# Filter windows and filtered outputs issued from the scalar engine's DMA queue in the middle phase

### Which function is being tuned?

```python
x = _layernorm(x + _L0_attn_ref(x, ...), axis=-1)
x = _layernorm(x + _L0_ffn_ref(x, ...), axis=-1)
x = _layernorm(x + _L1_attn_ref(x, ...), axis=-1)
x = _layernorm(x + _L1_ffn_ref(x, ...), axis=-1)
# in _L1_attn_ref, what the middle phase does:
beta = jax.nn.sigmoid(hs @ Wb)
fir = lambda x, w: _causal_dwconv(x.reshape(b, l, H * DV), w.reshape(H * DV, -1)).reshape(b, l, H, DV)
local_short = fir(vh, fir_short_w)     # 5 taps
local_long = fir(vh, fir_long_w)       # 64 taps
# in _delta_chunkwise, for each chunk of 32 tokens:
q = _l2norm(q)
k = _l2norm(k)
kb = k * beta[..., None]
A = jnp.where(tri_lo_strict, kb @ jnp.swapaxes(k, -1, -2), 0.0)
eye = jnp.eye(c, dtype=q.dtype)
inv = jax.scipy.linalg.solve_triangular(eye + A, jnp.broadcast_to(eye, A.shape), lower=True, unit_diagonal=True)
```

### What was edited?

The two stages that load the windows and store the filtered outputs leave SyncE's list of stages and join ScalarE's. They keep their places in the common order, their waits and their semaphores. The closing wait for the stores goes with them. SyncE keeps the loads of q, k and x, and the stores and gathers of the other job.

```diff
         @block.sync
-            def load_window(g):
-
-                if g >= 2:
-                    sp.wait_ge(bank_full[plan.bank(last_out(g - 2), "out")], plan.filled(last_out(g - 2), "out"))
-                sp.dma_start(window[g % 2][SPAN - OUTS:SPAN], v_v[g]).then_inc(window_in[g % 2], 16)
...
-            def store_filtered(g):
...
-            run(order, {"window": load_window, "filtered": store_filtered, "load": load, "scale": store_coef,
+            run(order, {"load": load, "scale": store_coef,
                         "keep": store_below, "gather_set": gather_set, "invert": store_inverse})
-            for n in range(2):
-                sp.wait_ge(filtered_stored[n], 16 * SIDES * K2 * GROUPS // 2)
...
         @block.scalar
         def _(act):
+            def load_window(g):
+
+                if g >= 2:
+                    act.wait_ge(bank_full[plan.bank(last_out(g - 2), "out")], plan.filled(last_out(g - 2), "out"))
+                act.dma_start(window[g % 2][SPAN - OUTS:SPAN], v_v[g]).then_inc(window_in[g % 2], 16)
+                for part in range(PARTS - 1):
+                    late = PARTS - 1 - part
+                    for b in range(batches):
+                        first = b * WINDOWS
+                        act.dma_start(window[g % 2][part * OUTS:(part + 1) * OUTS, first + late:first + WINDOWS],
+                                     v_v[g][:, first:first + WINDOWS - late]).then_inc(window_in[g % 2], 16)
+
+            def store_filtered(g):
+
+                for job in (last_out(g) - 1, last_out(g)):
+                    act.wait_ge(bank_read[plan.bank(job, "out")], plan.read(job, "out"))
+                for side in range(SIDES):
+                    for n, (name, _) in enumerate(KINDS):
+                        first = (side * K2 + n) * OUTS
+                        act.dma_start(filtered_v[name][g, side], out_sb[g % 2][first:first + OUTS])\
+                          .then_inc(filtered_stored[g % 2], 16)
+
...
-            run(order, {"made": take_made(act, copy), "out": take_out(act, copy), "squares": squares_of,
+            run(order, {"window": load_window, "filtered": store_filtered,
+                        "made": take_made(act, copy), "out": take_out(act, copy), "squares": squares_of,
                         "xT": evacuate("xT", xT), "beta": beta, "kT": evacuate("kT", kT)})
+            for n in range(2):
+                act.wait_ge(filtered_stored[n], 16 * SIDES * K2 * GROUPS // 2)
```

### Where does the old version spend its time?

The page is one execution under the profiler, slowest core; times in us unless marked ns, Lnnn a source line. Parts: engine busy times, 40 slices in busy tenths (PEclk is TensorE's granted clock), DMA queues, the critical chain, the costliest instruction groups (busy, mean ns, idle before and its releaser), DMA issues. The chain is left out here.

```text
span 987.3 us, 17535 instructions; the slowest of 8 cores (975.7 to 987.3 us)
## 1 busy us (share of the span) xinstructions
PE 808.6 (82%) x6392; PEld 689.9 (70%) x6392; DVE 585.8 (59%) x1832; ACT 404.3 (41%) x891; POOL 321.2 (33%) x504
## 2 busy tenths in 40 slices
PE   3587999989998885539666069998999999999996
PEld 2476877878787674439555058787888888887875
DVE  0477388686777853633357725669666676665430
ACT  1242353635445443336432012444465366446541
POOL 2022131221222121016440011347545455555640
PEclk9699899999999997667777555789799999999789
DMA  6200001010100100168864777102111111100000
GB/s 161 63 1 1 23 4 51 12 43 12 44 11 33 45 11 32 43 162 177 168 135 81 129 177 227 36 2 79 43 42 41 42 51 42 46 7 17 11 23 11
DMA packets 127588, 57.75 MB, mean 58 GB/s; under 512 B 88784, under 2 KB 126480, under 8 KB 127248
## 3 DMA queue, kind: packets, MB, share of 16 engines
q1 hardware_dynamic: 127504, 56.63, 23.6%
HBM read 38.69 MB, written 17.92 MB: 57 GB/s over the span
## 5 line engine op out<-in xcount | busy, mean ns | idle before, releaser
L409 POOL TENSOR_TENSOR a_shift<-a_mean_var,a_eps 128x2 f32<-128x2 f32 x32 | 6.5, 204 | 297.5 <-DVE a_mean_var L673 297.5
L690 DVE SCALAR_TENSOR_TENSOR a_cv<-a_raw,a_taps,a_cv 128x256 f32<-128x256 f32 x144 | 68.1, 545 | 8.1 <-ACT a_cv L556 7.3
L2314 PE MATMUL c_bank<-c_moe_w,c_moe_hidden 128*128 128x256 f32 x256 | 65.0, 405 | 0.0
L2297 PE MATMUL c_bank<-c_moe_xT,c_moe_w 128*128 128x256 f32 x256 | 61.6, 388 | 0.0
L770 PE MATMUL a_bank<-a_w,a_hidden 128*128 128x256 f32 x256 | 57.4, 382 | 3.1 <-ACT a_hidden L538 3.1
L883 PE MATMUL a_bank<-a_turned,a_w 128*128 128x256 f32 x256 | 57.2, 382 | 1.3 <-ACT a_turned L494 1.3
L1769 POOL TENSOR_TENSOR c_expd<-c_e,c_logit 128x16 f32<-128x16 f32 x16 | 46.4, 2900 | 35.8 <-DVE c_logit L2070 35.8
L770 PEld LDWEIGHTS a_bank<-a_w,a_hidden 128*128 128x128 f32 x256 | 48.0, 190 | 12.3 <-ACT a_hidden L538 6.1
L2314 PEld LDWEIGHTS c_bank<-c_moe_w,c_moe_hidden 128*128 128x128 f32 x256 | 50.6, 203 | 8.0
L1843 ACT ACTIVATE c_u<-c_bank 32x256 f32<-32x256 f32 x64 | 24.0, 374 | 73.6 <-PE c_bank L2210 72.9
L883 PEld LDWEIGHTS a_bank<-a_turned,a_w 128*128 128x128 f32 x256 | 48.3, 191 | 8.1 <-ACT a_turned L494 1.8
(11 more groups left out here) (297 smaller groups left out, 2057.2 us busy)
## 6 DMA issues: line engine op xcount, KB each, us to landing
c_moe_w<-in_moe_w SPq DMA_DIRECT2D x2, 2048.0 KB, 13.8
a_x<-in_x SPq DMA_DIRECT2D x8, 256.0 KB, 4.2
a_w<-in_w SPq DMA_DIRECT2D x2, 1024.0 KB, 10.5
scratch_xb<-a_xb SPq DMA_DIRECT2D x8, 256.0 KB, 2.2
scratch_q<-a_qkv_rows SPq DMA_DIRECT2D x8, 256.0 KB, 2.2
scratch_k<-a_qkv_rows SPq DMA_DIRECT2D x8, 256.0 KB, 2.5
scratch_v<-a_qkv_rows SPq DMA_DIRECT2D x8, 256.0 KB, 2.7
i_qk<-scratch_q SPq DMA_DIRECT2D x16, 128.0 KB, 4.1
```

Source lines behind the costliest of these rows:

```text
L690: ins = dve.scalar_tensor_tensor(cv[s][:, n, c], raw[s][:, n, c, j:j + TOK], taps[:, n, c, j:j + 1], cv[s][:, n, c], ALU.mult, ALU.add)
L2297: ins = pe.matmul(dst[:, n * TOK:(n + 1) * TOK], moe_w1[:, ch, m * P:(m + 1) * P], moe_xT[:, ch], start=(ch == 0), stop=(ch == C - 1))
L2314: ins = pe.matmul(dst[:, t * D:(t + 1) * D], moe_hidden[:, m, t * P:(t + 1) * P], moe_w2[:, m], start=(m == 0 and t == 0), stop=(m == M - ...
```

### What were the times without the change?

| | |
|---|---|
| time, median of 3 executions | 1006.08 us (990.41 to 1008.78) |
| span of the profiled execution, slowest core | 987.3 us (cores 975.7 to 987.3) |
| granted TensorE clock, median of the cores of each die | 0.866 and 0.871 |
| busy over the span: PE, DVE, ACT, POOL | 808.6, 585.8, 404.3, 321.2 us |
| transfers in the window 395 to 590 us | 87357 packets, 25.83 MB, 75513 packets under 512 B |
| window loads, five transfers per group | 512, 248 and 240 KB in total for each kind, 6.1 to 6.2 us to landing |

### What was expected?

The prediction took the middle phase to be bound by when the last tile's lower part is stored, every tile needing ACT. Stops of 34 us less 19, 8 and 2 gave +5 us; it forecast 1010 us, range 990 to 1026.

### Did it help?

New time over old: 1.0204, so slower.

| | before | after |
|---|---|---|
| time, median of 20 executions | 1000.53 us (lowest 983.27) | 1018.33 us (lowest 1001.16) |
| ratio of the undisturbed executions | 1 | 1.0204, 95% interval 1.0168 to 1.0239 |
| span of the profiled execution | 987.3 us | 1017.4 us |
| middle phase, median of the 8 cores | 141.8 us (141.1 to 144.6) | 155.5 us (149.4 to 158.7) |

The change made the kernel about 2% slower, some 20 us. In some executions part of the cores run at a lower granted clock and take longer; the ratios leave these executions out, the medians and the 30 us between the two spans do not. So the length of the middle phase is compared, core by core. It is read from the timelines: from GpSimd's clearing of `i_taps`, its first work in the phase, to its clearing of `c_state`, its first work in the next one.

The account below looks back on a forecast made before the run.

Parts of the forecast that it names:

- the hold-up at issue: On SyncE's queue in the middle phase: with DMA engines 86% busy, transfers held up at issue would move, not go.
- stops of ScalarE: On ACT before the last tile: four window groups about 28 us, first group's four stores 6, about 34 us added.
- its waits that go: On ACT: waits of 8.3 us for x and 10.6 us for a late output store, both, 19 us, should go.
- hidden in its idle time: On ACT's densest stretch, idle for 8 of 25 us: this idle time hides perhaps 8 us of the issues.
- given back at the end: Second set's gather no longer stands behind output stores; DVE's wait of 3.4 us before it shrinks by perhaps 2.
- The stores: On ACT: first group's four output stores add 4 x 1.6 = 6 us; a late store's 10.6 us wait goes.
- The rival named in the prediction: On ACT: no idle time hides issues, second group's stores cost 4.2 us each; +32 us, 1038 us; over 2% slower 15%.

### Why was the prediction wrong?

The forecast was 1010 us, a loss of 0.5% and most likely within 2%; the measured loss is 2.0%, clear of noise. It saw that the hold-up at issue moves from SyncE to ScalarE and stops its copies, and added up 34 us of stops, less 19 of waits that go, less 8 hidden in ScalarE's idle time, less 2 at the end of the phase, so +5. The main cause of the measured outcome is this stop: with the window loads alone on ScalarE the phase took 155.1 us, against 141.8 before and 155.5 with the whole change, and with all transfers left on SyncE and ScalarE only kept busy at the same places for similar times it took 157.8.

The terms, as means over the cores of the two profiles, each core against itself. "On time" are the four cores of the profile after that reached the phase by 424 us, as early as before; the other four ran at a lower granted clock and reached it some 15 us later. All are rounded. The third and the fourth term are what is left between two measured times: stops less waits against the delay of the last tile's kT copy (20.1 us, on time 17.4), and that delay against the length of the phase.

| term, us | predicted | eight cores | four on time |
|---|---|---|---|
| stops of ScalarE | 34 | 38.9 | 36.9 |
| its waits that go | -19 | -17.3 | -18.0 |
| hidden in its idle time | -8 | -1.5 | -1.5 |
| given back at the end | -2 | -8.0 | -7.7 |
| phase | +5 | +12.2 | +9.7 |

- **Stops.** Too small by 5 (3 on time); the eight cores had 36.7 to 42.7 us. Hold-ups of SyncE were taken as the price on ScalarE, but after the change SyncE's tile loads run beside them: on core 3 the first group's four shifted loads took 8.05 us to issue instead of 6.46. With ten window transfers issued at the very start of the phase, beside 21 tile loads, the issues took 28 us.
- **Waits that go.** Right within 2. Before, ScalarE waited 2.8 to 10.4 us for x and 9.4 to 11.2 us for the first late output store; after, neither wait is there.
- **Hidden in ScalarE's idle time.** This step failed most: 8 us were counted, 1.5 were found (from 3.5 us lost to 6.1 hidden on single cores). The idle time of the dense stretch before lay in gaps of 0.2 to 2.1 us in which ScalarE waited, mostly for PE, within the chain of a tile. When ScalarE stops, PE soon stops too (9.07 us for one kT copy), and the same short gaps come again behind the stop: ScalarE's waits for PE before its filter copies were 17.6 and 19.8 us on core 3 before, and 22.1 and 20.5 after.
- **At the end.** Too small by 6. From the last kT copy to the start of the second inversion it took 16.7 to 20.2 us before and 10.6 after. Before, SyncE issued output stores ahead of the gather that this inversion waits for; after, it issues the gather at once. In every kernel where ScalarE had the output stores this stretch took 10.6 us in the median, in every one where SyncE had them 14.5 to 19.1. After the change the second inversion is bound from another side. DVE's first inversion stands in its order behind the sum of squares of the last tile: it began 1.5 us after the last squares, at 102.1 instead of 76.2, and the second followed on every core after 23.7 us of DVE's own work, where 36 us lay between them before. From the first inversion on, the phase then takes a fixed 53.4 us. That bound was not in the prediction.
- **The stores.** That they should be nearly neutral was right in the sum: with the stores alone on ScalarE the phase was 4.7 us shorter. But the gain lies in the gather that comes free, and not in the wait that goes: the last kT copy was 1.9 us later there. Whether the gain is kept beside the windows is open: 155.5 us with both and 155.1 with the windows alone by all cores, 150.5 and 155.1 by those on time.

The errors of the hidden time and of the end nearly cancel, 10 us predicted for the two together and 9.5 measured. That is luck: the first was wrong, and the second had the right reason, a gather that no longer stands behind output stores, at a quarter of its size. The 7 us by which the phase was missed are the other two terms, 5 for the stops and 2 for the waits.

The rival named in the prediction, all stops in full and nothing hidden, +32 us, was nearly right that nothing is hidden but also priced the second group's stores, which come after the last kT copy and don't count.

The phase accounts for 10 to 12 of about 20 us (2.04% of the 983.27 us of the fastest execution before; the lower end of the interval, 1.0168, is 16.5 us). What remains was not settled, but it can be narrowed down. The cores whose mean granted clock was 0.860 to 0.870 had a span of 981.8 us in the median before (32 cores of the 14 executions taken beside the experiments), 989.4 with the change (39 cores of 20 executions) and 995.5 with the windows alone (14 cores of 6): at equal clock the change costs a core about 8 us. The rest lies in how far the slowest core is behind the others. In the eight executions of the change that the ratio counts, it had a clock of 0.832 to 0.856 and a span 4 to 14 us above that of the median core, 11 in the median; in six such executions of the kernel before it had 0.844 to 0.873 and was 3 to 9 us above, 5 in the median. Whether the change lowers the clock of such a core, or chance did, no run separates. Nor does one show why the late cores have the longer phases in the profile after; with the stores alone or the windows alone they have not.

The Trainium skill, page "DMA: Bandwidth & Descriptors", section "Issuing engines are not separate DMA queues", says that transfers issued by different engines end up on the same 16 DMA engines, and that issuing from several only saves the time of initiating them, "which is usually small relative to the DMA itself". The trace agrees with the first half: on core 3 the shifted window loads took 6.1 and 6.2 us to land in the median when SyncE issued them and 5.3 and 6.6 from ScalarE, and a store of the outputs took 1.6 us to issue before and after. The second half doesn't hold here: on the profiled core four shifted window loads took 8.77 us to issue, and such a load 6.2 to 7.1 us to land in the median. The measurement decides.

### What carries over to other kernels?

Before transfers go to a compute engine's queue, read in the trace how long their issues last, not how many there are: these took 0.3 to 0.5 us each at the least and up to 5.8 us in the kernel after, and every us stops the copies behind it. An engine with 41% busy time is no free engine if each tile passes through it several times; its short idle gaps are the chain's, and hid 1.5 of 38.9 us of stops here. Look at what stands in the old queue ahead of a transfer that the critical path waits for: taking the output stores out of SyncE's way, and nothing else, won 4.7 us of phase. Leave the many-packet loads with the engine that does nothing else, and see which fixed chain stands behind the last item.

### What did the runs show of the hardware?

- With the first two window groups at the very start of the phase, ScalarE was held for 28.0 us by their ten transfers, while SyncE issued 21 tile loads; a group of five alone held it 5.0 to 10.6 us in the trace after. The hold-up shows in no busy time.
- Both queues share the slowness: in that kernel the small transfers of the taps, issued by SyncE, landed so late that PE waited 13.0 us for them instead of 7.3.
- In one execution, cores ran the first phase at mean granted clocks of 0.92 and 0.86 over the same 210 us (1 is the level of 2.4 GHz), and reached the next phase 24 us apart. The kernels don't differ in that phase.
